# A sort-and-scan GNN kernel: crossing rows from the other direction's last state, a read ahead of four gathers, eight steps placed tile by tile

### Which function is being tuned?

```python
row = edge_index[0]                       # src, 212500 edges, 12500 nodes
seg_sum = segment_sum(edge_attr, row, num_segments=N)
seg_max = segment_max(edge_attr, row, num_segments=N)
cnt = segment_sum(ones, row, num_segments=N)
seg_mean = seg_sum / maximum(cnt, 1.0)
seg_max = where(cnt > 0, seg_max, 0.0)
h = concatenate([seg_sum, seg_max, seg_mean, u[batch]], axis=1)
h = relu(h @ W1 + b1) @ W2 + b2
x = layernorm(x + h)
```

### Which lines change?

Four things change.

- The reads of the crossing rows of the first two phases are gone. `change` takes the row's own state from `tail` of the other direction, the last state that the other scan left, and is called right after `cross_pairs`. The write for phase 0 comes after round 6 of the last phase.
- The read of the last part's crossing rows stands in front of the last four pair gathers, not behind them.
- The first eight steps, not only the first, are placed, picked and scattered tile by tile; the rows of places go to two banks in turn.
- In the closing stage ScalarE's `root` of a group comes after the relu two groups on, not one.

```diff
+    SINGLE = 2 * J
-    FIXR, FIXW = BASE[2] + 5, BASE[2] + 10
+    FIXW = BASE[2] + 6
+    GLATE = 4
-        pO = [banks[:, 1, 0:NT], banks[:, 7, P:P + NT]]
+        pO = [banks[:, 1 + b, 0:NT] for b in range(2)]
...
-            def pair_fix_read(a):
+            def pair_fix_write(a):
                 g.wait_ge(s_so[0], 16 * SO_UP[KB[a + 1] - 2])
                 g.wait_ge(s_so[1], 16 * SO_UP[KB[a + 1] - 1])
                 g.wait_ge(s_init, 16 * (1 + 2 * LAST + 3))
-                for d in range(2):
-                    g.wait_ge(s_fi, 2 * a + d + 1)
-                    if a:
-                        g.wait_ge(s_fo, a)
-                    g.indirect_dma_start(fixg[:, d, :], None, half_dram[a],
-                                         bass.IndirectOffsetOnAxis(fixi[:, 2 * a + d:2 * a + d + 1], 0)).then_inc(s_fg, 16)
-
-            def pair_fix_write(a):
                 g.wait_ge(s_fo, a + 1)
...
-            for k in range(K):
-                g.wait_ge(s_pos0, k + 1)
-                g.nop(nofuse=True)
-                g.indirect_dma_start(rows_dram[0], bass.IndirectOffsetOnAxis(pos[:, 0, k:k + 1], 0),
-                                     feat[:, 0, k, :], None).then_inc(s_scat[0], 16)
-            for j in range(1, J):
-                scatter(0, j, 0)
-            rounds(1, BASE[1], 0)
+            for s in range(SINGLE):
+                i, j = divmod(s, J)
+                g.wait_ge(s_feat[j], 16 * (i + 1))
+                g.wait_ge(s_id, s + 1)
+                for k in range(K):
+                    g.wait_ge(s_pos0, K * s + k + 1)
+                    g.nop(nofuse=True)
+                    g.indirect_dma_start(rows_dram[0], bass.IndirectOffsetOnAxis(pos[:, j, k:k + 1], 0),
+                                         feat[:, j, k, :], None).then_inc(s_scat[j], 16)
+            rounds(SINGLE // J, BASE[1], 0)
...
-            pair_gathers(1, 0, NPAIR)
+            pair_gathers(1, 0, NPAIR - GLATE)
             g.wait_ge(s_so[0], 16 * SO_UP[KB[LAST] + NP2 - 2])
             g.wait_ge(s_so[1], 16 * SO_UP[KB[LAST] + NP2 - 1])
             g.wait_ge(s_fi, 2 * LAST + 1)
-            g.indirect_dma_start(fixg[:, 0, :], None, scan_dram,
+            g.indirect_dma_start(fixg[:], None, scan_dram,
                                  bass.IndirectOffsetOnAxis(fixi[:, 2 * LAST:2 * LAST + 1], 0)).then_inc(s_fg, 16)
+            pair_gathers(1, NPAIR - GLATE, NPAIR)
             g.wait_ge(s_fs, 16)
...
-            def first_tiles():
+            def single_tiles(s, j, i):
+                if i:
+                    v.wait_ge(s_scat[j], 16 * K * i)
                 for k in range(K):
-                    v.wait_ge(s_G0, k + 1)
+                    n = K * s + k
+                    v.wait_ge(s_G0, n + 1)
+                    if n >= 2 * K:
+                        v.wait_ge(s_pos0, n + 1 - 2 * K)
...
-                v.wait_ge(s_fg, 16 * (2 * ph + 2 if ph < LAST else 2 * ph + 1))
+                if ph == LAST:
+                    v.wait_ge(s_fg, 16)
                 if ph:
                     v.wait_ge(s_fw, 32 * ph)
                 for d in range(2 if ph < LAST else 1):
-                    nc.vector.tensor_tensor(fixo[:, d, 0:F], fixg[:, d, 0:F], carry[:, d, 0:F], ALU.add)
+                    own = tail[:, 1 - d, :] if ph < LAST else fixg[:]
+                    nc.vector.tensor_tensor(fixo[:, d, 0:F], own[:, 0:F], carry[:, d, 0:F], ALU.add)
...
-                if k == 0 and not (isinstance(s, int) and s < 2):
+                if first:
+                    if n >= 2:
+                        t.wait_ge(s_pick, n - 1)
+                elif k == 0:
                     t.wait_ge(s_pick, K * (s - 1))
                 row = pO[k % 2] if first else pG[:, j % 2, k * NT:(k + 1) * NT]
...
-            root(0, 0, G)
             with a.Fori(1, GP) as m:
                 copy_h(2 * m, 0, G)
                 relu(2 * m, 0, G)
-                root(2 * m - 1, 1, G)
+                root(2 * m - 2, 0, G)
                 copy_h(2 * m + 1, 1, G)
                 relu(2 * m + 1, 1, G)
-                root(2 * m, 0, G)
+                root(2 * m - 1, 1, G)
             copy_h(GROUPS - 1, 0, GLAST)
+            root(GROUPS - 3, 0, G)
             relu(GROUPS - 1, 0, GLAST)
             root(GROUPS - 2, 1, G)
             root(GROUPS - 1, 0, GLAST)
```

More of the change, by code:

```diff
@@ L60, in gnn_kernel @@
     assert all(CB[ph] * CQ[ph] * K == R[ph] and CB[ph] % 2 == 0 for ph in (1, 2))
-    assert CB0[1] == 2 and CB0[2] > BASE[1]
+    assert CB0[1] >= SINGLE // J == 2 and CB0[2] > BASE[1]
     CH = [112, 78]
@@ L203, in gnn_kernel @@
         carry = sb("carry", [P, 2, 2 * F], f32)
-        fixg = sb("fixg", [P, 2, 2 * F], f32)
+        fixg = sb("fixg", [P, 2 * F], f32)
         fixo = sb("fixo", [P, 2, 2 * F], f32)
@@ L536, in pair_gathers @@
                                          bass.IndirectOffsetOnAxis(pairi[:, a, m:m + 1], 0)).then_inc(s_hp[a][m // PG], 16)
-            g.wait_ge(s_feat[0], 16)
-            g.wait_ge(s_id, 1)
-            for k in range(K):
-                g.wait_ge(s_pos0, k + 1)
-                g.nop(nofuse=True)
-                g.indirect_dma_start(rows_dram[0], bass.IndirectOffsetOnAxis(pos[:, 0, k:k + 1], 0),
-                                     feat[:, 0, k, :], None).then_inc(s_scat[0], 16)
-            for j in range(1, J):
-                scatter(0, j, 0)
-            rounds(1, BASE[1], 0)
+            for s in range(SINGLE):
[8 more added lines that the diff above has]
+            rounds(SINGLE // J, BASE[1], 0)
             rounds(BASE[1], BASE[2], 1)
-            rounds(BASE[2], FIXR, 2)
-            pair_fix_read(0)
-            rounds(FIXR, FIXW, 2)
+            rounds(BASE[2], FIXW, 2)
             pair_fix_write(0)
             rounds(FIXW, ROUNDS - 1, 2)
-            pair_fix_read(1)
             for j in range(J - 1):
@@ L714, in prepare @@
                 hots(oh_hi[:, j:j + 1, :, :], 1, NT, K * s, 1).then_inc(s_oh, 1)
-            def first_tiles():
+            def single_tiles(s, j, i):
+                if i:
+                    v.wait_ge(s_scat[j], 16 * K * i)
                 for k in range(K):
-                    v.wait_ge(s_G0, k + 1)
+                    n = K * s + k
+                    v.wait_ge(s_G0, n + 1)
+                    if n >= 2 * K:
+                        v.wait_ge(s_pos0, n + 1 - 2 * K)
                     nc.vector.scalar_tensor_tensor(
[L721 to L725, removed]
+                        out=picked[:, k, :], in0=pO[k % 2], scalar=1.0, in1=oh_hi[:, j, :, k],
+                        op0=ALU.mult, op1=ALU.mult, accum_out=posf[:, j % 2, k:k + 1]).then_inc(s_pick, 1)
+                    v.wait_ge(s_pick, n + 1)
+                    nc.vector.tensor_copy(pos[:, j, k:k + 1], posf[:, j % 2, k:k + 1]).then_inc(s_pos0, 1)
+                v.wait_ge(s_pos0, K * (s + 1))
                 v.sem_inc(s_pos, 1)
@@ L816, in scan_step, with sort_round @@
                             then(nc.vector.tensor_copy(tail[:, d, :], sc[:, b, 0 if d else n, :]))
-            def sort_round(i, first_round=False, last=False, count=None, scan=None, split=False):
+            def sort_round(i, first_round=False, last=False, count=None, scan=None, split=False, single=False):
                 for j in range(J):
@@ L833, in sort_round @@
                         scan_step(scan, J * (i - SCAN0[scan]) + j)
-                    if first_round and j == 0:
-                        first_tiles()
+                    if single:
+                        single_tiles(s, j, i)
                     else:
@@ L904, in change @@
                 for d in range(2 if ph < LAST else 1):
-                    nc.vector.tensor_tensor(fixo[:, d, 0:F], fixg[:, d, 0:F], carry[:, d, 0:F], ALU.add)
-                    last = nc.vector.tensor_tensor(fixo[:, d, F:2 * F], fixg[:, d, F:2 * F], carry[:, d, F:2 * F], ALU.max)
+                    own = tail[:, 1 - d, :] if ph < LAST else fixg[:]
+                    nc.vector.tensor_tensor(fixo[:, d, 0:F], own[:, 0:F], carry[:, d, 0:F], ALU.add)
+                    last = nc.vector.tensor_tensor(fixo[:, d, F:2 * F], own[:, F:2 * F], carry[:, d, F:2 * F], ALU.max)
                 last.then_inc(s_fo, 1)
@@ L912, in add_b2 @@
                                         ALU.add).then_inc(s_xb, 1)
-            sort_round(0, first_round=True)
+            sort_round(0, first_round=True, single=True)
             end_rows(0)
@@ L918, in _ @@
             then(nc.vector.tensor_scalar(bias1[:], w1u[:], ucol[:, 0:1], b1c[:, 0:1], ALU.mult, ALU.add))
-            sort_round(1, split=True)
+            sort_round(1, split=True, single=True)
             nc.vector.tensor_copy(node[:, R[0]:COLS], srck[:, R[0]:COLS]).then_inc(s_node, 1)
+            for i in range(SINGLE // J, CB0[1]):
+                sort_round(i)
             v.wait_ge(s_xn, 32)
@@ L942, in _ @@
                     cross_pairs(0)
-                if i == FIXR + 2:
                     change(0)
@@ L946, in _ @@
```

(28 more changed lines are left out.)

### What does the profiler show before the change?

One profiled execution on the slowest core, in us unless ns is written; L12 is line 12 of the kernel. 1 busy time (PEld: TensorE's weight loads), 2 busy tenths in 40 slices (PEclk: granted clock), 3 DMA queues, 4 the chain that ended last, 5 costly groups with the idle time before them and its releaser, 6 DMA issues.

```text
span 2452.8 us, 50214 instructions
## 1 busy us (share of the span) xinstructions
PE 1794.0 (73%) x12453; PEld 1410.6 (58%) x12453; DVE 1534.3 (63%) x7769; ACT 1232.6 (50%) x3975; POOL 1803.0 (74%) x1890
## 2 busy tenths in 40 slices
PE   7887777887877777787777877777777777610198
PEld 6666666666655666665566655555666666510055
DVE  9555554444466666666665457666676767549677
ACT  8554444445444455445544435444454445427722
POOL 0777777777777777777777777777777777777775
PEclk8687777768687677767777658666566656665555
DMA  3111111111315434543443224454545554437522
GB/s 74 24 26 26 26 26 27 27 26 26 89 27 117 95 64 103 118 93 67 100 87 71 42 70 90 110 128 113 135 111 133 114 129 104 97 122 287 198 50 49
DMA packets 584591, 209.50 MB, mean 85 GB/s; under 512 B 541359, under 2 KB 571370, under 8 KB 583226
## 3 DMA queue, kind: packets, MB, share of 16 engines
q1 hardware_dynamic: 524794, 170.62, 29.3%
q0 software_dynamic: 59712, 38.10, 7.3%
HBM read 87.39 MB, written 121.17 MB: 85 GB/s over the span
## 4 chain that ended last, share of the span: by engine, by line
POOL 45%; issue 25%; PE 9%; DVE 9%; DMA 8%; ACT 2%; POOLq 1%; ACTq 0%; DVEq 0%; SPq 0%
POOL sorted_rows L506 41%; DMA sorted_rows<-feat,pos 5%; DVE sc L787 4%; POOL sc L573 4%; PE banks L1126 3%; DMA feat<-in_edge_attr 2%; PE banks L1119 2%; ACT table L1271 1%; DVE sc L621 1%; PE banks L1108 1%; PE banks L1106 1%; PE banks L1098 1%; DVE picked L734 1%; PE banks L1062 1%; POOLq L504 1%
## 5 line engine op out<-in xcount | busy, mean ns | idle before, releaser
L506 POOL DMA_INDIRECT sorted_rows<-feat,pos x1657 | 1597.9, 964 | 509.4 <-issue 482.5
L1126 PE MATMUL banks<-table,work 128*128 128x98 f32 x3328 | 952.0, 380 | 0.0
L1119 PE MATMUL banks<-work 128*128 128x98 bf16 x1664 | 447.7, 269 | 441.9 <-ACT table L1271 441.7
L734 DVE SCALAR_TENSOR_TENSOR picked<-banks,work 128x98 f32<-128x98 f32 x1660 | 330.7, 256 | 679.0 <-PE banks L1127 669.0
L1126 PEld LDWEIGHTS banks<-table,work 128*128 128x128 f32 x3328 | 731.2, 271 | 0.3
L1119 PEld LDWEIGHTS banks<-work 128*128 128x128 bf16 x1664 | 206.2, 124 | 666.3 <-ACT table L1271 660.8
L1271 ACT ACTIVATE table<-banks 128x98 f32<-128x98 f32 x1664 | 422.8, 254 | 158.7 <-PE banks L1119 148.8
L787 DVE TENSOR_TENSOR_SCAN sc<-banks,xs 128x79 f32<-128x79 f32 (+3 forms) x1920 | 488.9, 327 | 2.1
L1127 PE MATMUL banks<-work,earlier 128*128 128x98 bf16 x1664 | 450.5, 271 | 0.0
L1262 ACT ACTIVATE earlier<-banks 128x512 bf16<-128x512 f32 x416 | 248.4, 597 | 365.4 <-PE banks L1108 364.0
L1258 ACT ACTIVATE loT<-banks 128x512 bf16<-128x512 bf16 x416 | 246.2, 592 | 146.1 <-PE banks L1098 131.4
(11 more groups left out here) (169 smaller groups left out, 1484.6 us busy)
## 6 DMA issues: line engine op xcount, KB each, us to landing
scanned_pairs<-sc SPq DMA_DIRECT2D x96, 416.0 KB
scanned_pairs<-sc SPq DMA_DIRECT2D x64, 448.0 KB
sorted_rows<-feat,pos POOLq DMA_INDIRECT x1661
feat<-in_edge_attr SPq DMA_DIRECT2D x415, 64.0 KB
xs<-sorted_rows SPq DMA_DIRECT2D x32, 643.5 KB
scanned_rows<-sc SPq DMA_DIRECT2D x4, 4032.0 KB
xs<-sorted_rows SPq DMA_DIRECT2D x32, 462.0 KB
xs<-sorted_rows SPq DMA_DIRECT2D x4, 2079.0 KB
```

Of the source, the lines that this page charges most:

```text
L506: g.indirect_dma_start(rows_dram[ph], bass.IndirectOffsetOnAxis(pos[0:parts, j, k:k + 1], 0), feat[0:parts, j, k, :], None).then_inc(s_sca ...
L734: nc.vector.scalar_tensor_tensor(out=picked[:, k, :], in0=pG[:, j % 2, k * NT:(k + 1) * NT], scalar=1.0, in1=oh_hi[:, j, :, k], op0=ALU.mu ...
L1119: mm(C, oh_lo[:, j, :, k], oh_hi[:, j, :, k], start=False, stop=True, skip_group_check=True).then_inc(s_C, 1)
L1126: mm(row, loTf[:, j % 2, k, :], table[:, k % 2, :], start=True, stop=False)
```

### How fast was the old version?

| | us |
|---|---|
| median of 3 runs | 2450.93 (2449.71 to 2451.84) |
| the profiled execution, its own time | 2454.57 |
| its span | 2452.8 |
| GpSimd (POOL) busy | 1803.0 (74%) |
| TensorE (PE) busy | 1794.0 (73%) |
| VectorE (DVE) busy | 1534.3 (63%) |
| ScalarE (ACT) busy | 1232.6 (50%) |
| scatters of sorted rows, GpSimd, 1657 of them | 1597.9 busy, 509.4 idle before them |

### Did it help?

Change in run time: -0.14%.

| | before | after |
|---|---|---|
| median of 21 runs, us | 2449.62 (2447.34 to 2452.85) | 2446.05 (2444.12 to 2447.61) |
| ratio, 95% interval | | 0.9986 (0.998 to 0.9992) |
| span of the profiled execution, us | 2452.8 | 2444.8 |
| GpSimd busy, us | 1803.0 | 1794.3 |

The changed kernel is faster by 3.6 us, 0.14%, where 6.3 us were forecast; the time of 2446.05 us lies in the forecast range, but the likeliest case, faster by over 0.2%, did not come.

A forecast was written before the change was run, and what follows sets the result against it. The prediction took GpSimd, issuing one indirect DMA about every 1.27 us, to bound the kernel from first scatter to last gather. Terms: -5.1 - 1.7 - 0.3 + 0.8 = -6.3 us, so 2444.6 us, range 2441.5 to 2447.5.

The forecast's parts named there:

- the likeliest case: Whole kernel: faster, chance 0.72, against 0.25 for within 0.2% and 0.03 for slower.
- Four reads: GpSimd's queue: four reads of the crossing rows, none waited for, each 0.98 us plus 0.30 us; removing them gains 5.1 us.
- The opening: Hole of 4.10 us before step 1's scatters: node numbers let them start near 69.85 instead of 71.74; 1.7 us gained.
- The danger that it named: Opening steps: PE and VectorE's chain at 1.5 us a tile for 31 tiles against GpSimd's 1.27, costing 7 us.
- The read in front of four gathers: Last part: read released near 2306.7, after the store's traffic; its wait moves in front of it; 0.3 us gained.
- The closing stage: End: VectorE waits about 1.5 us for the later square root, short waits give back half; 0.8 us lost.

### Why was the prediction right in direction and too large by 2.7 us?

The main cause of the gain is the four indirect reads that GpSimd no longer issues. With them alone out of the kernel before it took 2444.77 us against 2449.42 (ratio 0.9977, 0.9967 to 0.9987), 4.65 us less, more than the 3.6 us that the whole change gives. Two other parts of the change cost about 2.8 us, of which the prediction had seen 0.8, and it had taken the other part for a gain of 0.3. Of the 2.7 us by which the forecast gain was too large, the read in front of the gathers is about 1.4, the closing stage 0.9 and the opening 0.3.

- **Four reads, forecast 5.1 us.** Right. GpSimd issues an indirect DMA every 1.26 to 1.27 us through the scatter stage. In the trace before the change two reads each stood between two scatters 3.82 us apart; both gaps are gone without the reads, 2.55 us each. Measured with the reads alone out: 4.65 us.
- **The opening, forecast 1.7 us.** The prediction had the second step's scatters start as soon as the node numbers were written, 1.9 us earlier, less 0.2. Right in mechanism, slightly too large. With the eight steps alone placed tile by tile the gap from scatter to scatter shrank from 5.08 to 3.72 us, 1.4 us. The node numbers do hold the scatters, as the prediction said, but it reckoned with about 0.2 us from their end to the scatter's start, and that is 0.75 us in all four traces of kernels with these steps tile by tile (69.59 to 70.34 in the changed kernel). The danger that it named, a tile-by-tile chain slower than GpSimd, did not show: scatter 36 came 50.0 us after the first, against 51.1 to 52.6 us in the traces without the edit.
- **The read in front of four gathers, forecast 0.3 us gained.** This is the step that failed: by the traces it cost 1.1 to 1.6 us. The prediction saw that the read must wait for the last store, and put its release near the end of the store's traffic, 125.0 us after the last scatter. In the changed kernel it starts at 126.4, more than a microsecond after the traffic has ended (163 GB/s from 2295 to 2296 us, 4 GB/s from 2296 to 2297, read at 2297.26), and 12.9 us after the row numbers that it also waits for. Before the change it had started at 126.6, 0.30 us after the issue ahead of it, so there was almost no slack to move it up by; with only the reads out or only the steps tile by tile it already waited 0.08 and 0.23 us more than that in its old place. Then the order decides: one read and four gathers are five slots of 1.25 us, 6.25 us to the next gather, where the read's own way through VectorE and back took 4.6 to 4.95 us in the five traces with the read behind the gathers. With the old order of the roots in both, the stretch from the last scatter to that gather was 131.2 us with the read back behind the gathers instead of 132.8. By the time alone the difference was 0.55 us (2443.86 against 2444.41), so it rests on the traces. The Trainium skill, "DMA: Bandwidth & Descriptors", section "Anatomy of one DMA — SWDGE (gpsimd) path", says that the semaphore comes only once the last byte is confirmed in the target memory; that section describes DMAs of GpSimd's own queue and the store here is SyncE's, but the lag in this trace agrees with it.
- **The closing stage, forecast 0.8 us lost.** Right in mechanism, too small: it lost 1.3 to 1.7 us. A group's square root now stands behind the relu two groups on. VectorE's waits for it rose from 1.0 to 3.0 us, with a longest of 1.7, and behind the last gather it is VectorE's work that ends the stage: its last wait for a gather ended at 2426.16 in the changed kernel, and the 1.7 us stand in front of 2432.39. Half of the wait was thought to come back from idle time; 0.3 to 0.5 us of it did (2.0 us more of waits made the stretch 1.7 us longer, 1.8 us made it 1.3). With the old order in the changed kernel the stretch from the first gather of the last part to the end was 139.5 instead of 141.3 us and the time 2444.41 instead of 2446.05; with the new order alone in the kernel before it took 2450.63 us against 2449.05.

The sum of the parts as the traces show them, -5.1 - 1.4 + 1.1 + 1.7 = -3.7 us, meets the -3.6 us of the medians. By the times alone it is -4.65 - 1.7 + 0.55 + 1.6 = -4.2 us, with the 1.7 and the 0.55 within the spread. So the meeting to 0.1 us is luck in part. The kernel with the reads out, the tile-by-tile steps, the old roots and the old place of the read had the lowest median, 2443.86 us, ratio 0.9978 (0.9968 to 0.9987); the two next, 2444.41 with the read in front and 2444.77 with only the reads out, lie within the spread of it.

### What carries over to other kernels?

Where one queue issues at a steady pace, count its issues: each one removed is a whole slot (1.27 us here), each one put ahead of a dependent one is a slot paid. Moving an operation up hides its latency only if it is ready there: look for what it waits for as well as what waits for it, and do not take a store as landed when its traffic ends (here the release came more than a microsecond later). Deferring a short operation on a helper engine behind a longer one frees that helper, but the engine that ends the stage may be the one that waits.

### What did the hardware show that was not expected?

**The pace of GpSimd's issues is not the same in all executions.** The mean of the slots of 1.20 to 1.35 us, counted from 100 us on, was 1.2654 us in the profile before, 1.2642 in the profile after and 1.2625 to 1.2627 in the five experiments. Over some 1,620 slots one thousandth of a microsecond is 1.6 us, so the first two profiles differ by 2 us for this alone. What sets the pace of an execution stays open.

**An addition on VectorE lengthens an issue of GpSimd that starts just behind it.** Between 110 and 380 us VectorE adds b2 to x in 14 parts, one a round. The timeline of the kernel before has one such part, and the issue that started 0.08 us after it took 1.38 us where 0.96 is usual:

```profile
134.90 0.63 DVE L911 TENSOR_TENSOR xn<-xn,b2b 128x448 f32 x1
134.98 1.38 POOL L506 DMA_INDIRECT sorted_rows<-feat,pos  x1 [0.30 <-DVE pos L742]
...
136.66 0.96 POOL L506 DMA_INDIRECT sorted_rows<-feat,pos  x1 [0.30 <-issue]
```

In the changed kernel an issue that had begun before the addition kept its length:

```profile
229.56 0.96 POOL L511 DMA_INDIRECT sorted_rows<-feat,pos  x1 [0.30 <-issue]
...
229.90 0.63 DVE L916 TENSOR_TENSOR xn<-xn,b2b 128x448 f32 x1
...
230.83 0.95 POOL L511 DMA_INDIRECT sorted_rows<-feat,pos  x1 [0.30 <-issue]
```

All 98 additions of the seven traces follow one pattern. An issue that was already running when the addition began took 0.95 to 0.97 us. An issue that started 0.05 to 0.41 us after the addition (71 of them) ended 1.44 to 1.47 us after the addition's start, whenever it had started itself: from 0.05 it took 1.41 us, from 0.14 it took 1.32, from 0.40 it took 1.05. The addition takes 0.63 us, so each time some 0.82 us of the issue lay behind the addition's end. Two more issues started while an addition ran, one together with it and one 0.57 us after its start, and both kept 0.96. In the other 25 cases only the issue already running met the addition. The lengthening is 4.6 us in all in the trace before (13 issues) and 1.9 us in the trace after (6), so 2.7 us of the 8.0 between the two profiles hang on how the two engines' rounds fall together; in the experiments it is 2.7 to 4.1 us (10 to 12 issues), so it is no effect of the change that could be counted on. No run took the addition away, so the cause is read from the order of events; that the issue's end keeps its distance from the addition's start, whenever the issue began, leaves little room for another. The Trainium skill, "SBUF — State Buffer", section "Who interferes with whom", says that a VectorE instruction with two SBUF inputs contends with a GpSimd instruction that reads SBUF; the addition has two, and the row at 134.98 agrees.

The 8.0 us add up as follows: +0.5 us from a later first scatter, -1.9 from there to scatter 4, -5.1 for the reads, -2.7 for the lengthened issues, -1.9 for the pace, +0.5 for the hole near 1465 us, +1.1 and +1.7 at the end. That is -7.8, which leaves 0.2 us. The opening gave more here than the 1.4 us of the edit alone (the gap from scatter to scatter fell from 5.07 to 3.01 us), most likely because TensorE's granted clock rose early in that execution: from 67 us on it was 1.00, the level of 2.4 GHz, where in the other traces with these steps tile by tile it stayed at 0.50 to 70 us. A pair of fp32 matmuls of the places took 0.40 to 0.42 us there instead of 0.70.
